# Routing in a fused adaptive FFN kernel: token-major logits, and the top-2 choice made in two halves

## The edit

In `prepare` the router bias is broadcast over all partitions as 8 values, in place of one value per partition. In `route` the hidden vectors become the stationary operand: each tile of 128 tokens gives token-major 128x8 logits, and VectorE gathers them with the bias added; ScalarE's copy and TensorE's transposes of the logits are gone. The low parts of chunks 4 to 7 move from VectorE to GpSimd. The choice, 20 steps, is made for chunks 0 to 3 between the scalings of chunks 5 to 7 and behind them, and for chunks 4 to 7 between the experts of chunks 1 and 2. At the end of `route` stand now the first two experts' first layer and Gelu of chunk 0, its mask copies and transposes, and the gate copy, which stood in `experts`. In `experts` two of the eight row maxima of the second layer's weights come ahead of the first weighing instead of four; the others come at experts 0 to 5 of chunk 0 and the row steps at expert 6 instead of 4.

```diff
 def route(nc, w):
+                def logit(c):
+                    wait_low(pe, c)
+                    need(pe, gathered, c - 3)
                     for t in range(TILES):
-                        last = nc.tensor.transpose(turn_bank[k][:, t * P:(t + 1) * P], logit_t[:, k, t * P:(t + 1) * P],
-                                                   w["ident"][:, :])
-                    last.then_inc(turned, 1)
+                        tokens = w["hid"][:, c * CH + t * P:c * CH + (t + 1) * P]
+                        out = logit_bank[c % 4][:, t * NE:(t + 1) * NE]
+                        nc.tensor.matmul(out, tokens, w["rw_high"][:, 0:NE], start=True, stop=False)
+                        last = nc.tensor.matmul(out, tokens, w["rw_low"][:, 0:NE], start=False, stop=True)
+                    last.then_inc(logit_ready, 1)
...
-                occupy(nc, w, bank[6], 28)
+                pe.wait_ge(hid_scaled, CHUNKS)
+                for n in range(EARLY_HIDDEN):
+                    rhs = w["hid"][:, 0:CH]
+                    nc.tensor.matmul(hid_bank[n][:, :], w["w1_high"][:, n * P:(n + 1) * P], rhs, start=True, stop=False)
+                    nc.tensor.matmul(hid_bank[n][:, :], w["w1_low"][:, n * P:(n + 1) * P], rhs,
+                                     start=False, stop=True).then_inc(h1_ready, 1)
+                occupy(nc, w, bank[6], 8)
+                pe.wait_ge(mask_ready, 1)
+                for t in range(TILES):
+                    last = nc.tensor.transpose(mask_bank[:, t * P:(t + 1) * P],
+                                               w["mask_pad"][:, t, :, :].rearrange("p g n -> p (g n)"), w["ident"][:, :])
+                last.then_inc(mask_turned, 1)
+                occupy(nc, w, bank[6], 4)
...
+                choose_exp(nc, w, act, 0)
                 nc.scalar.activation(spare[:, :], w["b1"][:, 0:1], ACT.Gelu)
+                for n in range(EARLY_HIDDEN):
+                    act.wait_ge(h1_ready, n + 1)
+                    nc.scalar.activation(w["act_h"][:, n, :], hid_bank[n][:, :], ACT.Gelu,
+                                         bias=w["b1"][:, n:n + 1])
+                act.wait_ge(mask_turned, 1)
+                nc.scalar.activation(w["gate_t"][:, :], mask_bank[:, :], ACT.Copy)
...
+                for c in range(CHUNKS):
+                    scale(c)
+                    if 1 <= c <= LOW_V:
+                        low(c - 1)
+                    if c >= 2:
+                        gather(c - 2)
+                    if c == 5:
+                        choices(0, 2)
+                    elif c == 6:
+                        choices(2, 6)
+                    elif c == 7:
+                        choices(6, 12)
+                gather(CHUNKS - 2)
+                choices(12, CHOICES)
+                gather(CHUNKS - 1)
+
+            @block.gpsimd
+            def _(pool):
+                for c in range(LOW_V, CHUNKS):
+                    pool.wait_ge(hid_high, c + 1)
+                    part = w["hid"][R:P, c * CH:(c + 1) * CH]
+                    nc.gpsimd.tensor_tensor(part, hid32[R:P, c % 2, :], part.bitcast(F32), ALU.subtract).then_inc(hid_low_g, 1)
+                wait_low(pool, CHUNKS - 1)
+                pool.wait_ge(w["gates_ready"], 1)
+                mask_copies(nc, w, 0).then_inc(mask_ready, 1)
 def experts(nc, w):
-        LARGEST_STEPS = {(0, 0): 4, (0, 1): 5, (0, 2): 6, (0, 3): 7}
+        LARGEST_STEPS = {(0, 0): 2, (0, 1): 3, (0, 2): 4, (0, 3): 5, (0, 4): 6, (0, 5): 7}
+        CHOICE_STEPS = {(1, 0): (0, 3), (1, 1): (3, 6), (1, 2): (6, 9), (1, 5): (9, 12),
+                        (2, 0): (12, 15), (2, 1): (15, 18), (2, 2): (18, CHOICES)}
...
+                gate(0, 0)
+                gate(0, 1)
+                hidden(0, 2)
...
+                        if (c, n) == (1, 6):
+                            choose_exp(nc, w, act, 1)
...
-                        if (c, n) == (0, 4):
+                        if (c, n) == (0, 6):
                             row_scales()
+                        if (c, n) in CHOICE_STEPS:
+                            for step in range(*CHOICE_STEPS[c, n]):
+                                choose(nc, w, v, me, 1, step)
...
-                for i in range(4):
+                for i in range(2):
                     largest(i)
```

More of the change, by code:

```diff
@@ L466, in _ @@
                                                 bcast_mid(bank[2][:, 0:R], 2), high.bitcast(F32), ALU.subtract))
+EARLY_CHUNKS = 4
+EARLY_TILES = EARLY_CHUNKS * TILES
+EARLY_HIDDEN = 2
+CHOICES = 20
+def choose(nc, w, v, me, group, step):
+    at = slice(0, EARLY_TILES) if group == 0 else slice(EARLY_TILES, CHUNKS * TILES)
+    logits, a, b, pick1, pick2, whole = (w[n][:, at, :] for n in ("logits", "gate_a", "gate_b", "pick1", "pick2", "gate_whole"))
+    max1, max2, top, wt1, wt2 = (w[n][:, at] for n in ("max1", "max2", "gate_top", "wt1", "wt2"))
+    high, low = w["gate_high"][:, at, :], w["gate_low"][:, at, :]
+    prio = bcast_mid(w["prio"][:, :], at.stop - at.start)
+    values, maximum, pick = (logits, max1, pick1) if step < 6 else (b, max2, pick2)
+    if step == 12:
+        v.wait_ge(w["exp_ready"], group + 1)
+    elif step > 0:
+        me.wait()
+    if step in (0, 6):
[4 more added lines that the diff above has]
+        me.add(nc.vector.tensor_tensor(a, a, prio, ALU.mult))
+    elif step in (3, 9):
+        me.add(nc.vector.tensor_reduce(top, a, AX_X, ALU.max))
+    elif step in (4, 10):
+        me.add(nc.vector.tensor_tensor(pick, a, bcast_last(top, NE), ALU.is_equal))
+    elif step == 5:
+        me.add(nc.vector.scalar_tensor_tensor(b, pick1, -3.0e38, logits, ALU.mult, ALU.add))
+    elif step == 11:
+        nc.vector.tensor_tensor(top, max2, max1, ALU.subtract).then_inc(w["gap_ready"], 1)
+    elif step == 12:
+        me.add(nc.vector.tensor_scalar(wt1, wt2, 1.0, None, ALU.add))
+    elif step == 13:
+        me.add(nc.vector.reciprocal(wt1, wt1))
+    elif step == 14:
+        me.add(nc.vector.tensor_tensor(wt2, wt2, wt1, ALU.mult))
+    elif step == 15:
+        me.add(nc.vector.tensor_tensor(pick1, pick1, bcast_last(wt1, NE), ALU.mult))
+    elif step == 16:
+        me.add(nc.vector.tensor_tensor(pick2, pick2, bcast_last(wt2, NE), ALU.mult))
+    elif step == 17:
+        me.add(nc.vector.tensor_tensor(whole, pick1, pick2, ALU.add))
+    elif step == 18:
+        me.add(nc.vector.tensor_copy(high, whole))
+    else:
+        nc.vector.tensor_tensor(low, whole, high.bitcast(F32), ALU.subtract).then_inc(w["gates_ready"], 1)
@@ new lines, in choose_exp, with mask_copies @@
+def choose_exp(nc, w, act, group):
+    at = slice(0, EARLY_TILES) if group == 0 else slice(EARLY_TILES, CHUNKS * TILES)
+    act.wait_ge(w["gap_ready"], group + 1)
+    nc.scalar.activation(w["wt2"][:, at], w["gate_top"][:, at], ACT.Exp).then_inc(w["exp_ready"], 1)
+def mask_copies(nc, w, c):
+    for part, g in ((w["gate_high"], 0), (w["gate_low"], 2)):
+        src = part[:, c * TILES:(c + 1) * TILES, :].bitcast(F32)
+        for i in range(2):
+            last = nc.gpsimd.tensor_copy(w["mask_pad"][:, :, g + i, 0:NE], src)
+    if c > 0:
+        last = nc.gpsimd.tensor_copy(w["mask_pad"][:, :, 0, NE:2 * NE], w["gate_whole"][:, c * TILES:(c + 1) * TILES, :])
+    return last
@@ L472, in route, with wait_low @@
         s = Memory(nc, scope, "route_")
-        bank = s.banks(7)
-        hid_bank, logit_bank, turn_bank = bank[0:2], bank[2:4], bank[4:6]
+        bank = s.banks(8)
+        hid_bank, logit_bank, mask_bank = bank[0:2], bank[2:6], bank[7]
         hid32 = s.sb("hid32", [P, 2, CH])
[L476 to L479, removed]
         spare = s.sb("spare", [P, 1])
[L481 to L502, removed]
+        hid_ready, hid_scaled, hid_high, hid_low, hid_low_g = (
+            s.sem(n) for n in ("hid_ready", "hid_scaled", "hid_high", "hid_low", "hid_low_g"))
+        logit_ready, gathered = s.sem("logit_ready"), s.sem("gathered")
+        dve, mask_ready, mask_turned, h1_ready = (s.sem(n) for n in ("dve", "mask_ready", "mask_turned", "h1_ready"))
+        LOW_V = 4
+        def wait_low(engine, c):
+            if 0 <= c < LOW_V:
+                engine.wait_ge(hid_low, c + 1)
+            elif c >= LOW_V:
+                engine.wait_ge(hid_low_g, c - LOW_V + 1)
         with nc.Block() as block:
@@ L537, in _ @@
-                chunks(pe, step)
-                occupy(nc, w, bank[6], 28)
+                    rhs = w["hid"][:, c * CH:(c + 1) * CH]
+                    nc.tensor.matmul(hid_bank[c % 2][:, :], w["mix_high"][:, :], rhs, start=True, stop=False)
+                    nc.tensor.matmul(hid_bank[c % 2][:, :], w["mix_low"][:, :], rhs, start=False, stop=True).then_inc(hid_ready, 1)
+                def logit(c):
+                    wait_low(pe, c)
+                    need(pe, gathered, c - 3)
+                    for t in range(TILES):
+                        tokens = w["hid"][:, c * CH + t * P:c * CH + (t + 1) * P]
[3 more added lines that the diff above has]
```

(107 more changed lines are left out.)

87 lines of the change are left out of this document (17 added, 70 removed).

## The program it belongs to

```python
# first layer; x is 64 x 64 x 256
proj = einsum('bsd,kd->bsk', x, input_basis) * cond_256[:, None, :]
hidden = einsum('bsk,kr->bsr', proj, orthogonalize(mode_to_rank)) * cond_64[:, None, :]
y = einsum('bsr,ro->bso', hidden, output_basis)
logits = y @ router_w + router_b                       # 8 experts
weights, index = top_k(softmax(logits), 2)
weights = weights / sum(weights)                       # the mask holds them at index, 0 elsewhere
h1 = gelu(einsum('btd,nde->btne', y, W1) + b1)         # exact gelu
x = x + sum_n((einsum('btne,nef->btnf', h1, W2) + b2) * mask[..., None])
# second layer
x = x + quantised_ffn(modulated_rms_norm(attention(x)))
```

## Baseline

| | |
|---|---|
| median of 3 runs | 562.27 us |
| the profiled execution's own time | 558.47 us |
| its span in the profile | 556.4 us |
| mean granted TensorE clock | 0.978 |
| TensorE matmul busy | 503.5 us (90%) |
| VectorE busy | 427.6 us (77%) |
| ScalarE busy | 356.2 us (64%) |
| GpSimd busy | 192.4 us (35%) |

### Its profile

How to read it: one execution, slowest core, us unless ns; L and a number is a source line. 1 busy time by engine, 2 the same in 40 slices (tenths; PEclk the granted TensorE clock), 3 DMA queues, 4 the chain that set the end, 5 groups by cost and what they waited for, 6 DMA issues and landing times. The chain is left out here.

```text
span 556.4 us, 12282 instructions
## 1 busy us (share of the span) xinstructions
PE 503.5 (90%) x4595; PEld 349.0 (63%) x4595; DVE 427.6 (77%) x984; ACT 356.2 (64%) x681; POOL 192.4 (35%) x248
## 2 busy tenths in 40 slices
PE   8999779799999999999997999999999565998797
PEld 3676335477787878888885777777777452333242
DVE  4889978698857576666754798888889487699887
ACT  0635525366466565746464658898998891999594
POOL 3000000569920000100001667777775174556400
PEclk9999999899999999999999999999999888999989
DMA  6940000022222232323220000000000000000025
GB/s 210 359 165 1 1 1 1 0 77 83 91 86 86 77 96 78 96 76 97 78 57 0 2 3 4 2 3 5 2 4 3 1 1 0 1 1 0 1 101 201
DMA packets 16554, 29.93 MB, mean 54 GB/s; under 512 B 4696, under 2 KB 4984, under 8 KB 16240
## 3 DMA queue, kind: packets, MB, share of 16 engines
q1 hardware_dynamic: 13312, 25.56, 14.3%
q10 hardware_dynamic: 3056, 3.56, 1.9%
q0 software_dynamic: 128, 0.03, 0.0%
HBM read 24.84 MB, written 4.31 MB: 52 GB/s over the span
## 5 line engine op out<-in xcount | busy, mean ns | idle before, releaser
L830 ACT ACTIVATE moe_high<-moe_act_h 128x512 fp32r<-128x512 f32 x64 | 40.4, 631 | 63.0 <-DVE moe_act_h L911 62.0
L1362 POOL TENSOR_TENSOR att_probs<-att_probs,att_inv 128x512 f32<-128x512 f32 x63 | 66.8, 1091 | 38.1 <-DVE att_inv L1280 38.0
L894 DVE TENSOR_TENSOR moe_low<-moe_act_h,moe_high 128x512 fp32r<-128x512 f32 x64 | 46.5, 727 | 25.6 <-ACT moe_high L830 24.4
L996 POOL COPY mask_pad<-gate_high 128x32 f32<-128x32 f32 x16 | 5.0, 344 | 171.3 <-POOLq L504 97.5
L911 DVE TENSOR_TENSOR moe_act_h<-moe_act_h,big 128x512 f32<-128x512 f32 x56 | 40.5, 723 | 17.8 <-ACT moe_act_h L841 17.8
L742 PE MATMUL main_bank<-moe_high,w_high 128*128 128x512 f32 x128 | 51.5, 402 | 1.7 <-DVE moe_low L894 1.7
L841 ACT ACTIVATE moe_act_h<-main_bank,b 128x512 f32<-128x512 f32 x64 | 43.6, 682 | 13.5 <-PE main_bank L713 13.2
L742 PE MATMUL main_bank<-moe_low,w_high 128*128 128x512 f32 x128 | 50.7, 396 | 0.0
L742 PE MATMUL main_bank<-moe_high,w_low 128*128 128x512 f32 x128 | 50.4, 394 | 0.0
L1728 PE MATMUL ffi_bank<-ffi_xq,ints_t 128*128 128x512 bf16 (+1 forms) x192 | 46.4, 389 | 3.6 <-DVE big L1753 3.3
L1274 DVE TENSOR_REDUCE att_sums<-att_probs 128x8 f32<-128x512 f32 x64 | 42.3, 669 | 5.9 <-ACT att_probs L1395 5.6
(11 more groups left out here) (279 smaller groups left out, 1303.1 us busy)
## 6 DMA issues: line engine op xcount, KB each, us to landing
big<-gate_dram SPq DMA_DIRECT2D x56, 256.0 KB, 3.2
x_all<-in_x SPq DMA_DIRECT2D x8, 512.0 KB, 10.1
out<-ffo_y SPq DMA_DIRECT2D x8, 512.0 KB, 2.6
big<-in_w ACTq DMA_DIRECT2D x1, 1024.0 KB, 8.1
big<-in_w SPq DMA_DIRECT2D x1, 1024.0 KB, 19.4
big<-in_down ACTq DMA_DIRECT2D x1, 704.0 KB, 16.1
big<-in_gate ACTq DMA_DIRECT2D x1, 640.0 KB, 10.4
big<-in_up ACTq DMA_DIRECT2D x1, 640.0 KB, 12.5
```

Source lines behind the costliest of these rows:

```text
L830: nc.scalar.activation(high[:, n % 2, :], act_h[:, n % 2, :], ACT.Copy).then_inc(high_ready, 1)
L894: nc.vector.tensor_tensor(low[:, n % 2, :], act_h[:, n % 2, :], high[:, n % 2, :].bitcast(F32), ALU.subtract).then_inc(low_ready, 1)
L1362: nc.gpsimd.tensor_tensor(part, part, bcast_last(inv[:, g, :], SEQ), ALU.mult).then_inc(norm_ready, 1)
```

## A guess before measuring

Bound first by a serial chain of small VectorE steps, then in the expert stage by TensorE fed by several chains. Of 9.2 us gained, 4.6 stay after the wait for GpSimd, less 1.1 for the clock: 558.8 us, range 554.0 to 562.8.

## Measured

New time over old: 1.0055, so slower.

| | before | changed |
|---|---|---|
| median of 20 runs each | 562.37 us (556.47 to 564.36) | 562.97 us (559.44 to 565.01) |
| ratio, changed to before | | 1.0055, 95% interval 1.0029 to 1.0081 |
| the profiled execution's own time | 558.47 us | 561.89 us |
| its span | 556.4 us | 560.1 us |
| mean granted clock | 0.978 | 0.957 |

A forecast was written before the change was run, and what follows sets the result against it.

The forecast's parts named there:

- First weighing near 98.2 us, 9.2 us earlier: End of routing into expert stage: first weighing by a gate starts near 98.2 us instead of 107.44, 9.2 us earlier.
- The early gates: In the routing stage: the gates of the choice's early half are done near 94.3 us.
- the gate copy's end: End of the routing stage: the gate copy is done near 96.4 us, and the expert stage opens near 97.
- Row steps 4.7 us later than they would have been, against the weighings: Expert stage, VectorE: quantisation steps computed two experts later, ready near 117.6 us, not 113.
- TensorE idles about 5 us for GpSimd, and 4.6 of 9.2 us are left: Weight transposes: GpSimd's 33.4 us end near 151.0, TensorE arrives near 145.9 and idles; 4.6 us of gain left.
- 0 to 2.5 us for the clock after the pause: Behind TensorE's wait for GpSimd: a lower granted clock costs 0 to 2.5 us; 1.1 us taken off the gain.
- The later half's choice fits into VectorE's waits in chunks 1 and 2, at no cost: Expert stage: eight remaining steps and the later half's choice fit VectorE's waits for ScalarE, 0.7 us per expert.
- the way to a clearly slower kernel, near 566 us: Chunks 1 and 2: 20 added steps, about 6 us, slow VectorE's chain and GpSimd's quantisation; over 1% slower 0.07.

## Afterwards

### Why the prediction was wrong

The main cause of the outcome: the routing gained 3.2 us where 9.2 were forecast, and the change spent that and more by computing the second layer's row steps (the quantisation steps of its weights) two experts later. GpSimd's rounding of the weights, 33 us of serial work behind those steps, already ended in the kernel before just as TensorE wanted its result. With the steps late TensorE stood still for 2.85 us, against 0.56 before, and turned the weights 78.9 us after the routing's first scaling, against 77.5. With the row maxima and steps alone put back, the weights were turned at 76.1 us, with no wait, and the changed kernel went from 558.58 to 556.76 us (both with 12 filler products in TensorE's pause ahead of attention, where the clock had fallen in a profiled execution); with the logits made expert-major as before the same edit took it from 557.96 to 553.9 us.

Point by point:

- **First weighing near 98.2 us, 9.2 us earlier: this is the step that failed.** It came at 102.73. Counted from the stage's first scaling it took 26.2 us instead of the 20.1 forecast and the 29.4 before: a gain of 3.2, not 9.2, and 1.2 of the 3.2 are two row maxima that only moved behind it. The forecast had priced the removed and halved steps at full clock and on free engines. The early gates were ready 19.5 us after the first scaling instead of 16.2, and from there to the gate copy's end it took 5.0 us instead of 2.1; these two make the 6.1 us. Three things lie in them:
  - The clock. TensorE's granted clock fell at about 82.3 us, in the third chunk of 8-column products, and stayed at half to 99 us. Before that TensorE had been busy without a gap since 79 us, with 8-column products for more than half of the time; with 512-column logits the clock was 1.00 up to 90 us, though TensorE was less busy. So it was in each of the eight profiles: it fell between 81 and 84 us in the four with 8-column products and not before 90 in the four with 512. The timeline of the changed kernel at the fall:

```profile
82.13 0.25 PE L573 MATMUL route_bank<-rw_low,hid 128*128 128x8 f32 x1
...
82.24 0.35 PE L572 MATMUL route_bank<-rw_high,hid 128*128 128x8 f32 x1
```

  - The queue. Eight fillers stood in TensorE's queue ahead of the mask transposes. At half clock they took 3.17 us, against 1.90 at full clock, and the masks, copied by GpSimd at 96.8, were turned at 99.76 only. In the kernel with 512-column logits and the clock at 1.00 it took 2.15 us from the gates to the gate copy's end, as forecast. The changed kernel:

```profile
96.44 0.36 POOL L529 COPY mask_pad<-gate_low 128x32 f32<-128x32 f32 x2
...
96.76 3.17 PE L98 MATMUL route_bank<-filler 128*128 128x512 bf16 x8
...
99.76 0.60 PE L591 MATMUL route_bank<-ident,mask_pad 128*128 128x128 f32 x4
...
100.40 0.60 ACT L608 ACTIVATE gate_t<-route_bank 128x512 fp32r<-128x512 f32 x1 [2.72 <-PE route_bank L591]
```

  - GpSimd beside VectorE. GpSimd's subtraction of a 64x512 low part took 1.27 to 1.39 us, against 0.69 on VectorE, and three 128x128 steps of VectorE with two operands that met one took 0.80, 0.93 and 0.92 us instead of 0.29. The reduction inside the same stretch kept its 0.29, and the comparison beside it ended 0.15 us after GpSimd did:

```profile
88.53 1.39 POOL L659 TENSOR_TENSOR hid<-route_hid,hid 64x512 fp32r<-64x512 f32 x1 [1.49 <-ACT hid L600]
...
88.82 0.29 DVE L492 TENSOR_REDUCE big<-big 128x16 f32<-128x128 f32 x1
89.14 0.93 DVE L494 TENSOR_TENSOR big<-big 128x128 f32<-128x128 f32 x1
```

    That is what the Trainium skill says in "SBUF — State Buffer", section "Who interferes with whom": a VectorE instruction with two SBUF inputs and a GpSimd instruction that reads SBUF exclude each other for the whole instruction, and a reduction never contends. This trace agrees, with 0.93 us against 0.29.

  With the 512-column logits back, the steps at their old place and the clock at 1.00, the first weighing came at 25.6 us with four maxima ahead of it, 1.2 us more than two take: 24.4 like for like. So in that execution the 8-column products and their clock were worth 1.8 of the 6.1 us missed, or up to 3.3 (estimate) if one adds the 1.53 us that VectorE then waited for an Exp, against 0.18 in the changed kernel. The rest was not isolated; GpSimd's longer subtractions lie in it, and the three collisions, 1.8 us in sum.

- **Row steps 4.7 us later than they would have been, against the weighings: held.** From first weighing to steps took 14.7 us before and 19.7 in the changed kernel; the forecast had 19.4. GpSimd's 33.4 us were 32.9.

- **TensorE idles about 5 us for GpSimd, and 4.6 of 9.2 us are left: the mechanism held, the gain ahead of it was mis-sized.** TensorE waited 2.85 us. With 3.2 us won instead of 9.2, less 5.0 for the later steps, nothing is left: the weights are turned 78.9 us after the first scaling, 77.5 before.

- **0 to 2.5 us for the clock after the pause: of the right kind, and seen.** Of four profiled executions with that wait of 2.85 to 2.87 us one fell to half clock behind it, for about 3.4 us, which is 1.7 us of TensorE's work; three did not.

- **The later half's choice fits into VectorE's waits in chunks 1 and 2, at no cost: this missed too, by about 1 us.** From the first weighing to the weight transposes TensorE took 47.6 us before, its wait left out, and 48.8 and 48.7 us in the two kernels that had the row steps back and all added steps in place, at full clock. In both it has a new wait of 0.6 us for VectorE just behind the first choice steps of chunk 1. No run took the added steps away, so this price is read from traces and not isolated. As the way to a clearly slower kernel, near 566 us, they fell: with the row steps back TensorE found its weights ready.

What stays open: 1.3 us of lateness at the transposes is 0.24% (it is the same at the end of the expert stage), and the ratio says 0.55%, the medians 0.1%. The later falls of the clock, in the new wait and ahead of attention, differ from one execution to the next by more than the rest. With filler before attention in both kernels the medians lay 2.4 us apart (556.17 and 558.58), so a difference is left without that start. No run counted how often the clock falls in the new wait.

### What to carry to other kernels

Before moving small work off a serial stretch, list what else starts from the same engine's queue: here the steps that start a 33 us chain on a third engine came 5.0 us later against the weighings, and the stretch gained 3.2. Price a moved step by what will run beside it, and products with few columns by what they do to the clock. And look at the fillers in a queue: they are harmless in a wait, but what stands behind them pays for each (eight took 1.90 us at full clock and 3.17 at half).

### What the runs showed of the hardware

In the changed kernel the clock fell while TensorE's rows show it busy without a gap (from 79 us on, fall at 82.3), in products of 8 columns. Two 512-column fillers behind every eight of them did not bring it back: it fell at about 81.7 us, in the second chunk, and from 82 to 103 us the clock of that kernel was 0.50. The kernel with 512-column logits and the row steps back was busy for 6.4 of the 8 us from 82 to 90 and kept 1.00, the changed one for 8.0 of 8. Busy time in the profile is thus no measure of what keeps the clock.

One and the same pause ahead of attention, 2.45 us, left the clock at 1.00 in the profiled execution of the kernel before and at half for 10 us in that of the changed kernel. A pause of 2.47 us in `route` brought it to half in one kernel with 512-column logits, and one of 2.46 us left it at 1.00 in the other. The Trainium skill states in "TensorE: Matmul & The Clock Gate", section "Part 1: The HAM clock gate (the "warmup" mystery)", that the monitor's window runs free of the kernel's start, so that the same kernel meets it at another phase each time. Equal pauses with two outcomes agree with that; no run here shows the monitor's window itself. That the pause matters is shown by the times: 12 fillers in it left no run of the kernel before above 557.56 us, where it reached 565.05 without them.
